# Low parts and small steps of an attention stage moved between VectorE, GpSimd, ScalarE and TensorE

## The diff under test

- The low part of the exponentials was computed by VectorE (256 columns) and GpSimd (1024 columns); GpSimd now computes all 1280.
- The low part of keys and queries was made by TensorE, which subtracted the high part in the bank by a product with a negative identity, and copied out by ScalarE. Now VectorE subtracts the high part from the bank and writes the low part, in the same slot soon after the high part.
- The null key's score is now the start value of each row maximum, so that the separate maximum is gone for all units but the first. The addition `max null` and the product `shares` go from VectorE to GpSimd; `max null` comes after the transfer of the row.
- The turned maxima stand 9 places after the negation and no longer 4 (`NGP`).
- The first normalization goes from VectorE to ScalarE; GpSimd makes its bias.
- Keys and queries of a unit are projected from 13 heads ahead (was 12).

```diff
 HOLD = 4
-NGP = 4
+NGP = 9
...
 ORDER = (("copy v",), ("take y",), ("take y",), ("scores", 0), ("max", 0), ("take y",), ("place",),
          ("project v",), ("high p",), ("place",), ("max", 1), ("place",), ("project qk",), ("slow",),
-         ("high qk",), ("scores", 1), ("scores", 2), ("place",), ("low p",), ("max", 2), ("slow",), ("slow",),
-         ("place",), ("values", 0, 1, 2), ("low qk",), ("values", 3), ("copy qk",), ("slow",), ("slow",),
-         ("place",))
+         ("high qk",), ("scores", 1), ("copy qk",), ("scores", 2), ("place",), ("low p",), ("max", 2), ("slow",),
+         ("slow",), ("place",), ("values", 0, 1, 2), ("values", 3), ("slow",), ("slow",), ("place",))
...
     def row_max(u):
-        step("max all", u)
-        mark("mfin", u, by="c_dr")
-        yield
+        if u == 0:
+            step("max all", u)
+            mark("mfin", u, by="c_dr")
+            yield
         step("max negate", u)
         mark("ng", u, by="c_dr")
         yield
-        step("max null", u)
-        mark("nm", u, by="c_dr")
         yield from pause(NGP)
         yield from take()
         step("max turn", u, free)
@@ -251,6 +242,9 @@
         release(("mrow", u))
         mark("mdma", u, by="c_mrow", n=64)
         yield
+        step("max null", u)
+        mark("nm", u, by="c_nm")
+        yield from pause(3)
         step("null exp", u)
         mark("pn", u, by="c_aj")
         yield
...
         b, g = divmod(u, 4)
+        step("shares", u)
+        mark("sh", u, by="c_sh")
...
         yield from pause(12)
-        dv("normalize")
+        dv("normalize", by="c_na")
         yield from pause(6)
...
-        at(o - 12 if u else -10, proj_qk, u, "k", 0)
-        at(o - 11 if u else -10, proj_qk, u, "k", 1)
-        at(o - 10 if u else -9, proj_qk, u, "q", 0)
-        at(o - 9, proj_qk, u, "q", 1)
+        first = o - 13 if u > 1 else o - 12
+        at(first if u else -10, proj_qk, u, "k", 0)
+        at(first + 1 if u else -10, proj_qk, u, "k", 1)
+        at(first + 2 if u else -9, proj_qk, u, "q", 0)
+        at(first + 3, proj_qk, u, "q", 1)
...
-            elif name == "low qk":
-                u, kind, pp, k = a
-                hi = KH if kind == "k" else QH
-                w.wait_ge(*at("hi", u, kind, pp))
-                e.matmul(bank_of_proj(k), NID16[:, :], hi[:, pp, :], start=False, stop=True,
-                         skip_group_check=True).then_inc(s["c_pj"], 1)
...
             elif name == "r turn":
                 b, free = a
-                w.wait_ge(*at("y", 16 * b + 15))
+                w.wait_ge(*at("sh", 4 * b + 3))
...
-            elif name == "copy qk":
-                u, kind, pp, k = a
-                lo = KL if kind == "k" else QL
-                w.wait_ge(*at("lo", u, kind, pp))
-                e.activation(lo[:, pp, :], bank_of_proj(k), ACT.Copy).then_inc(s["c_aj"], 1)
...
+            elif name == "normalize":
+                b, = a
+                w.wait_ge(*at("rs", b))
+                w.wait_ge(s_wl, 3)
+                w.wait_ge(s_wh, 3)
+                w.wait_ge(*at("uh", 0))
+                w.wait_ge(*at("ul", 0))
+                w.wait_ge(*at("wgt", 0))
+                for q in range(4):
+                    i = e.activation(X1[:, 4 * b + q, :], XA[:, b % 2, q, :], ACT.Identity, bias=SH1[:, q:q + 1],
+                                     scale=RS[:, q:q + 1])
+                i.then_inc(s["c_na"], 1)
...
+            elif name == "copy qk":
+                u, kind, pp, k = a
+                hi, lo = (KH, KL) if kind == "k" else (QH, QL)
+                w.wait_ge(*at("hi", u, kind, pp))
+                w.wait_ge(*at(kind + "dma", u - 1))
+                e.tensor_tensor(lo[:, pp, :], bank_of_proj(k), hi[:, pp, :], ALU.subtract).then_inc(s["c_dj"], 1)
             elif name == "max":
                 n, part, k, _ = a
                 u, j = divmod(n, 4)
                 ab, pp = j % 2, j // 2
                 w.wait_ge(*at("mx_pe", n, part))
                 w.wait_ge(s_const, 1)
-                w.wait_ge(*at("mfin", u - 2))
+                w.wait_ge(*at("ng", u - 2))
+                if u:
+                    w.wait_ge(*at("ns", u // 4))
+                null = 4 * (u % 4) + 2 * pp + ab
                 for q, c0 in MAX_TILES[part]:
                     width = 128 * (q + 1)
                     w.wait_ge(s["c_ttr"], n_ttr - 1)
                     e.tensor_tensor_reduce(JUNK[:, n_ttr % 2, 0:width], PS[:, 2 + k, c0:c0 + width], M0[:, 512 - width:512],
-                                           1.0, -3e38, ALU.add, ALU.max,
+                                           1.0, NS[:, u // 4 % 2, q, null:null + 1] if u else -3e38, ALU.add, ALU.max,
                                            MXV[:, u % 2, q, 2 * ab + pp:2 * ab + pp + 1]).then_inc(s["c_ttr"], 1)
                     n_ttr += 1
...
                 w.wait_ge(*at("ns", u // 4))
-                e.tensor_tensor(four(MM, u), four(MXV, u), null_of(u), ALU.max).then_inc(s["c_dr"], 1)
+                e.tensor_tensor(four(MXV, u), four(MXV, u), null_of(u), ALU.max).then_inc(s["c_dr"], 1)
             elif name == "max negate":
                 u, = a
-                w.wait_ge(*at("mfin", u))
+                w.wait_ge(*at("mx", 4 * u + 3, 2))
+                if u == 0:
+                    w.wait_ge(*at("mfin", u))
                 w.wait_ge(*at("mT", u - 2))
-                e.tensor_scalar(negated(u), MM[:, u % 2, :, :], -1.0, None, ALU.mult).then_inc(s["c_dr"], 1)
-            elif name == "max null":
-                u, = a
-                w.wait_ge(*at("ng", u))
-                w.wait_ge(*at("pn", u - 2))
-                e.tensor_tensor(four(NMD, u), negated(u).rearrange("p q (ab pp) -> p q ab pp", ab=2), null_of(u), ALU.add).then_inc(s["c_dr"], 1)
-            elif name == "low p":
-                n, = a
-                for seg in range(3):
-                    w.wait_ge(*at("exp", n, seg))
-                w.wait_ge(*at("hc", n))
-                w.wait_ge(*at("pv", n - PBUF))
-                e.tensor_tensor(PL[:, n % PBUF, 0:PSPLIT], PF[:, n % PBUF, 0:PSPLIT], PH[:, n % PBUF, 0:PSPLIT],
-                                ALU.subtract).then_inc(s["c_lc"], 1)
+                w.wait_ge(*at("nm", u - 2))
+                e.tensor_scalar(negated(u), MXV[:, u % 2, :, :], -1.0, None, ALU.mult).then_inc(s["c_dr"], 1)
...
+                w.wait_ge(*at("sh", n // 4 - 2))
...
-                if j == 3:
-                    i = e.tensor_tensor(ratios(b)[:, :, 4 * g:4 * g + 4].rearrange("p q (pp ab) -> p q pp ab", pp=2),
-                                        RD[:, u % 2, :, :].rearrange("p (pp ab) q -> p q pp ab", pp=2),
-                                        PN[:, u % 3, :, :].rearrange("p q (ab pp) -> p q pp ab", ab=2), ALU.mult)
...
+            elif name == "max null":
+                u, = a
+                w.wait_ge(*at("ng", u))
+                w.wait_ge(*at("pn", u - 2))
+                e.tensor_tensor(four(NMD, u), negated(u).rearrange("p q (ab pp) -> p q ab pp", ab=2), null_of(u), ALU.add).then_inc(s["c_nm"], 1)
+            elif name == "shares":
+                u, = a
+                b, g = divmod(u, 4)
+                w.wait_ge(*at("y", 4 * u + 3))
+                w.wait_ge(*at("rT", b - 2))
+                e.tensor_tensor(ratios(b)[:, :, 4 * g:4 * g + 4].rearrange("p q (pp ab) -> p q pp ab", pp=2),
+                                RD[:, u % 2, :, :].rearrange("p (pp ab) q -> p q pp ab", pp=2),
+                                PN[:, u % 3, :, :].rearrange("p q (ab pp) -> p q pp ab", ab=2),
+                                ALU.mult).then_inc(s["c_sh"], 1)
...
             elif name == "low p":
                 n, = a
                 for seg in range(3):
                     w.wait_ge(*at("exp", n, seg))
                 w.wait_ge(*at("hc", n))
                 w.wait_ge(*at("pv", n - PBUF))
-                e.tensor_tensor(PL[:, n % PBUF, PSPLIT:1280], PF[:, n % PBUF, PSPLIT:1280], PH[:, n % PBUF, PSPLIT:1280],
-                                ALU.subtract).then_inc(s["c_lp"], 1)
+                e.tensor_tensor(PL[:, n % PBUF, :], PF[:, n % PBUF, :], PH[:, n % PBUF, :], ALU.subtract).then_inc(s["c_lp"], 1)
...
                 e.tensor_scalar(VE[:, :], MV[:, :, 1], EPS, None, ALU.add).then_inc(s_ve0, 1)
-                w.wait_ge(s_ve0, b + 1)
-                e.tensor_tensor(RS[:, :], VE[:, :], MHALF[:, :], ALU.pow).then_inc(s["c_pg"], 1)
+                w.wait_ge(s_ve0, 2 * b + 1)
+                e.tensor_tensor(RS[:, :], VE[:, :], MHALF[:, :], ALU.pow).then_inc(s_rs0, 1)
+                e.tensor_scalar(NME[:, :], MV[:, :, 0], -1.0, None, ALU.mult).then_inc(s_ve0, 1)
+                w.wait_ge(s_rs0, b + 1)
+                w.wait_ge(s_ve0, 2 * b + 2)
+                e.tensor_tensor(SH1[:, :], NME[:, :], RS[:, :], ALU.mult).then_inc(s["c_pg"], 1)
```

More of the change, by code:

```diff
@@ L31 @@
 PBUF = 3
-PSPLIT = 256
 SCAT = 2
@@ L47 @@
```

(41 more changed lines are left out.)

## The program it belongs to

```python
x = x + attention(x);  x = layernorm(x)
# attention: 16 heads of 64, per batch of 512 tokens
q, k, v = x @ Wq, x @ Wk, x @ Wv
k, v = concat(k, null_k), concat(v, null_v)          # one more key and value for all
att = einsum('bhtd,bhsd->bhts', q, k) * exp(logit_scale) / sqrt(64)
att = where(causal, att, finfo(att.dtype).min)
y = einsum('bhts,bhsd->bhtd', softmax(att), v) @ Wo
# mixture of experts: 32 experts, the best 4 of the kept groups, 640 places each
w, idx = gate(x, wg)
xe = rows of x put at their experts' places          # (32, 640, 128)
h = silu(einsum('ecd,edh->ech', xe, w1)) * einsum('ecd,edh->ech', xe, w3)
out = einsum('ech,ehd->ecd', h, w2) * weight of the row
z = silu(x @ sw1) * (x @ sw3) @ sw2
x = layernorm(x + sum of a token's rows of out + z)
```

## Baseline

| what | before |
|---|---|
| median of 3 executions | 1123.34 us (1123.3 to 1126.13) |
| the profiled execution's own time | 1118.65 us |
| its span in the trace | 1116.5 us |
| TensorE products, busy | 896.1 us, 80% |
| VectorE busy | 744.9 us, 67% |
| ScalarE busy | 664.1 us, 59% |
| GpSimd busy | 609.8 us, 55% |

### Its profile

The page is one execution under the profiler, slowest core; times in us unless marked ns, Lnnn a source line. Parts: engine busy times, 40 slices in busy tenths (PEclk is TensorE's granted clock), DMA queues, the critical chain, the costliest instruction groups (busy, mean ns, idle before and its releaser), DMA issues.

```text
span 1116.5 us, 25910 instructions
## 1 busy us (share of the span) xinstructions
PE 896.1 (80%) x9035; PEld 656.7 (59%) x9035; DVE 744.9 (67%) x2612; ACT 664.1 (59%) x1267; POOL 609.8 (55%) x518
## 2 busy tenths in 40 slices
PE   5769999999898899999999989865666666666726
PEld 2346776677676676766767767754444555444512
DVE  3557988988998998998998999981532222221206
ACT  4467887887797797787888878751212322222314
POOL 6033444467466556557537637755316666666655
PEclk9889999999999999999999999995877977777858
DMA  5664686553343334434333424004023333333237
GB/s 149 174 213 149 186 223 163 153 134 92 75 106 94 86 91 100 108 73 112 87 94 87 115 59 115 31 2 149 27 73 110 116 92 110 98 110 90 74 125 277
DMA packets 100465, 126.21 MB, mean 113 GB/s; under 512 B 18707, under 2 KB 61162, under 8 KB 99312
## 3 DMA queue, kind: packets, MB, share of 16 engines
q1 hardware_dynamic: 91120, 107.70, 34.9%
q0 software_dynamic: 9216, 16.86, 4.8%
HBM read 33.96 MB, written 42.24 MB: 68 GB/s over the span
## 4 chain that ended last, share of the span: by engine, by line
PE 40%; DVE 20%; issue 11%; another core or an unknown queue 11%; ACT 9%; SPq 5%; DMA 5%; DVEq 0%; ACTq 0%; POOL 0%; POOLq 0%
PE PS L1074 6%; DVE JUNK L1299 4%; SPq L1730 4%; PE PS L927 4%; PE PS L896 4%; PE PS L953 3%; PE PS L950 3%; DMA Q<-QL 3%; ACT PH L1166 2%; DVE PL L1324 2%; PE PS L971 2%; PE PS L916 2%; PE PS L972 2%; PE PS L973 2%
## 5 line engine op out<-in xcount | busy, mean ns | idle before, releaser
L1623 POOL TENSOR_TENSOR PL<-PF,PH 128x1024 f16<-128x1024 f32 x128 | 275.6, 2153 | 324.7 <-ACT PH L1166 311.7
L1299 DVE CUSTOM_DVE_ANT_0 JUNK<-PS,M 128x512 f16<-128x512 f32 (+3 forms) x512 | 237.6, 485 | 53.8 <-PE PS L927 52.6
L1160 ACT ACTIVATE PF<-PS 128x512 f32<-128x512 f32 (+1 forms) x384 | 188.1, 527 | 73.8 <-PE PS L953 58.4
L1656 POOL DMA_INDIRECT y_rows<-BIG,Q x160 | 155.7, 973 | 107.1 <-ACT BIG L1213 60.1
L1166 ACT ACTIVATE PH<-PF 128x1280 f16<-128x1280 f32 x128 | 162.0, 1265 | 0.0
L927 PE MATMUL PS<-K,Q 128*128 128x512 f16 (+3 forms) x512 | 132.9, 305 | 30.0 <-DMA Q<-QL 18.8
L950 PE MATMUL PS<-Q,K 128*128 128x512 f16 (+3 forms) x512 | 151.9, 305 | 5.6 <-ACT PF L1160 5.2
L1647 POOL DMA_INDIRECT xe_rows<-PAY,DEST x128 | 127.9, 1000 | 44.3 <-issue 30.5
L953 PE MATMUL PS<-Q,K 128*128 128x512 f16 (+3 forms) x512 | 149.1, 304 | 0.0
L971 PE MATMUL PS<-VH,PH 128*128 128x65 f16 x1280 | 137.7, 195 | 13.0 <-DVE Y L1347 8.9
L973 PE MATMUL PS<-VH,PL 128*128 128x65 f16 x1280 | 137.9, 194 | 0.0
(11 more groups left out here) (220 smaller groups left out, 2075.1 us busy)
## 6 DMA issues: line engine op xcount, KB each, us to landing
K<-KH SPq DMA_DIRECT2D x128, 128.0 KB, 2.4
Q<-QH SPq DMA_DIRECT2D x128, 128.0 KB, 2.4
xe_rows<-PAY SPq DMA_DIRECT2D x20, 520.0 KB, 3.9
Q<-xe_rows SPq DMA_DIRECT2D x32, 325.0 KB
K<-KL SPq DMA_DIRECT2D x64, 128.0 KB, 2.4
Q<-QL SPq DMA_DIRECT2D x64, 128.0 KB, 2.6
y_rows<-PAY SPq DMA_DIRECT2D x16, 512.0 KB, 4.8
K<-in_L_ffn_w_dram SPq DMA_DIRECT2D x96, 64.0 KB
```

The lines of the kernel that those rows point to most:

```text
L1160: e.activation(PF[:, n % PBUF, c0:c0 + width], PS[:, k, 0:width], ACT.Exp).then_inc(s["c_exp"], 1)
L1299: e.tensor_tensor_reduce(JUNK[:, n_ttr % 2, 0:width], PS[:, 2 + k, c0:c0 + width], M0[:, 512 - width:512], 1.0, -3e38, ALU.add, ALU.max, M ...
L1623: e.tensor_tensor(PL[:, n % PBUF, PSPLIT:1280], PF[:, n % PBUF, PSPLIT:1280], PH[:, n % PBUF, PSPLIT:1280], ALU.subtract).then_inc(s["c_lp ...
L1656: e.indirect_dma_start(out=y4[:, :], out_offset=bass.IndirectOffsetOnAxis(ap=XE[:, x_ % 6, k, 128:129].bitcast(I32), axis=0), in_=OUT[:, x ...
```

## A guess before measuring

The prediction took nearly full TensorE and VectorE to bound the attention stage together, with TensorE, losing least (25 to 50 us), deciding. 1123 minus about 38 gave 1085 us, between 1064 and 1108; chance of faster by over 0.3%: 0.88.

## Measured

New time over old: 1.0042, so close to no change.

The changed kernel takes 1128.43 us in the median (1124.89 to 1131.31, 31 runs), beside 1123.3 us for the kernel before (1117.91 to 1134.1, 31 runs). The ratio is 1.0042, with a 95% interval from 1.0027 to 1.0056. The forecast was 1085 us. The profiled execution took 1130.04 us, with a span of 1128.3 us beside 1116.5 us before; these two executions differ by more than the medians do.

A forecast was written before the change was run, and what follows sets the result against it.

The forecast's parts named there:

- The sum: Whole kernel: 1123 minus about 38 is 1085 us, with the rest after 745 us unchanged.
- two full engines: Attention stage, about 60 to 745 us: TensorE busy 185.4 us and VectorE 184.0 us in a 200 us stretch.
- TensorE's term: Attention stage: 36 subtraction products gone, 14.0 us modelled in 200; half to all counted, 25 to 50 us over the stage.
- What counts is that both lose work: Attention stage: neither full engine alone, TensorE or VectorE, sets the time; TensorE, losing least, should decide.
- the forecast had 66: VectorE, attention stage: net loss of some 18.6 us of work in 200, or 66 us over the stage.
- The way to the other side: GpSimd's small steps come late; VectorE and ScalarE wait up to 2.7 us, 0.4 us more a head than saved; 1140 us.
- kept off the path: GpSimd, attention stage: near 140 us busy in 200; its low part, wanted a head later, shouldn't be on the path.

## Afterwards

### Why the prediction was wrong

The forecast was 1085 us, 3.4% faster; the kernel became 0.42% slower (ratio 1.0042, 1.0027 to 1.0056). The sum said that TensorE, which loses least of two full engines, decides, and that what it loses, taken as 38 us, comes off the time. It thereby took TensorE's idle time as fixed. Between ScalarE's first and last high-part operation TensorE's busy time fell from 633.6 to 611.6 us and its idle time rose from 59.0 to 86.7 us.

The main cause of the slower kernel is a part that the sum had at nothing, the later place of the turned maxima: undone alone, it brings the changed kernel from 1.0042 to 0.9951. A second part that it had at nothing, the start value of the reductions, costs about as much once the first is gone, some 10 us each. The rest of the miss is that the greatest part of the work taken off VectorE had not been setting the time, and that TensorE's term was too large.

**The later place of the turned maxima was not priced at all.** The forecast did not mention it. This one number (`NGP`, 9 places and not 4), with nothing else changed, made the kernel before 1.27% slower (1125.65 beside 1110.93 us, ratio 1.0092 to 1.0162). With it alone put back to 4, the changed kernel is 0.49% faster than before (ratio 0.9951, 0.9907 to 0.9996), so it decides the sign, though the interval ends just short of 1. It removes the waits that it aims at (TensorE before the turning 13.1 to 4.8 us, ScalarE 12.8 to 1.3 us). In the same run the waits for the turned Y rise from 1.0 to 9.9 us and those for the output product from 6.3 to 11.0. The generator of the maxima holds its queue while it pauses, and the small jobs share one bank; that this pushes the others into worse moments fits those waits, but was not tried by itself, and in the changed kernel the wait for the turned Y stays when the old place returns (14.1 and 13.5 us). That the place costs time is shown; by which wait is open.

**The reduction with a start value per partition was taken to cost nothing.** The forecast counted only the separate maximum that it saves (587 ns, 9 times in 200 us). But each of the 496 reductions takes some 60 ns more: 749 against 688 ns for 512 columns, 346 against 285 for 128. That is 30 us of VectorE, more than the 13.1 us that the separate maxima had cost in the attention stage. With a constant again they take 689 ns for 512 columns. With the maxima back at their old place, the constant start value brings the ratio from 0.9951 to 0.9862, about 10 us. With the later place it brings nothing that can be measured (1.0029 beside 1.0042): a cost shows only where no greater one hides it. In the better of these two kernels the turning also stands one place later, so a small part of the 10 us may be due to that.

**"What counts is that both lose work" failed for VectorE.** VectorE was 92% busy in the steady stretch and the forecast took it as a limit beside TensorE. The direct test is the kernel before with the low part of P wholly on GpSimd: VectorE's busy time falls by 67 us, and the kernel takes 1117.32 us beside 1110.93, 0.57% more. The operations taken away had been busy 116.5 us, so 50 us came back in others: the additions for NMD went from a mean of 865 to 1479 ns, and the normalizations from 602 to 943 ns. Part of the busy time was waiting in disguise. The shortest addition for NMD takes 165 ns and the median one 172 in the kernel before, the longest 2294; with the longer GpSimd operation the median is 1894. (This run also lengthens GpSimd's operation, from 2.15 to 2.62 us, so it doesn't show what less work on VectorE alone would bring.) The forecast subtracted operations at their measured mean, as if the rest of the engine would stay.

**But VectorE had no room for more.** In the changed kernel, giving back its quarter of the low part gives 1.0366, and giving back the small steps gives 1.0376. The parts hang together: the whole low part on GpSimd is worth 3.2% where the subtractions of keys and queries, 78 us in the attention stage, have come to VectorE, and costs 0.6% where they haven't. Work moved off VectorE made room for them; the one such move that was tried without them brought nothing. Over the whole change VectorE's busy time fell by 26.6 us (744.9 to 718.3); the forecast had 66.

**TensorE's term was right in kind and too large.** The forecast took half to all of the modelled time of the products that went, 25 to 50 us, and 38 for the sum. TensorE's busy time fell by 26.4 us (896.1 to 869.7). On the clock, taking the low parts of keys and queries off it is worth 0.7%, some 8 us: with that part alone undone the ratio is 1.0113 instead of 1.0042.

**GpSimd was sized right.** Its operation takes 2.62 us a head where 2.7 was forecast. The way to the other side that the forecast named, that GpSimd's small steps come late, was not what made the kernel slower: with them back on VectorE it took 1162.44 us beside 1112.63. The price that the forecast gave that way does not come out of its own terms either: 0.4 us more for each of 128 heads is 51 us, which gives 1174 us and not 1140. In the kernel with the old place, ScalarE does wait 28.6 us for GpSimd's null addition, so GpSimd is not off the path altogether. The greater lead of the projections, which the forecast passed over too, was worth 1.5% within the change.

What stays: without the later place and the start value, the rest of the change is 1.4% faster (0.9862), 15 us, where 38 were forecast. Of the missing 23 us, 12 are the size of TensorE's term (its busy time fell by 26 us in that kernel too). The other 11 lie in waits between engines none of which is full, and their cause stays open. In the 500 us from 200 to 700, the pieces of the chain of waits that no busy engine explains ("issue") add up to 109 us in that kernel, and to 37 before; GpSimd's own work, which the forecast kept off the path, has 53 us of that chain, and none before. Which hand-over of one engine to another costs most of it was not isolated.

### What to carry to other kernels

Before the work of a nearly full engine is priced, ask what its busy time is made of: a 16-element operation with a mean of 865 ns, where the median one takes 172, is mostly a wait, and it moves to the next operation of its kind. Where several engines run in step, price every part of a change by its own run, the delays and places too, since a pause meant to remove a wait can cost as much as real work (here 1.27%). A variant that saves one operation of some 0.4 us a unit and adds 60 ns to sixteen others is a loss of engine time that a row by form shows at once.

### What the runs showed of the hardware

The reduction of VectorE (a tensor added, the maximum written out) takes 58 to 61 ns more when its start value is read from SBUF per partition than when it is a constant, at each of the four widths: 346 against 285 ns for 128 columns, 476 against 418 for 256, 608 against 548 for 384, 749 against 688 for 512. The Trainium skill, "VectorE: DVE Perf Modes", section "Scalar operands", allows either form and gives no price; here the constant is the cheaper one.

A small VectorE operation can stand for the whole of a GpSimd operation. In the changed kernel one form, 16 elements a partition, takes from 175 to 2293 ns (the tile view of DF; durations are minimum, median and maximum):

```profile
L1486 DVE TENSOR_SCALAR DF<-IF x8: 175/2287/2293, 214.1 to 801.2; 128x16 f32<-128x16 f32 x8
```

One of them in the timeline of VectorE, and GpSimd's operation at the same time (start, us, engine and operation):

```profile
307.37 2.29 DVE L1486 TENSOR_SCALAR DF<-IF 128x16 f32<-128x16 f32 x1
```

```profile
307.01 2.62 POOL L1617 TENSOR_TENSOR PL<-PF,PH 128x1280 f16<-128x1280 f32 x1 [2.32 <-ACT PH L1150]
```

It ends at 309.66 us and GpSimd's at 309.63. GpSimd's own operation hardly stretches: 2116 to 2293 ns for 1024 columns before, 2603 to 2659 ns for 1280 after. The operations of VectorE that read the bank keep their time too (the subtraction for VL takes 684 ns in both kernels). The Trainium skill, "SBUF — State Buffer", section "SBUF: two separate sides", calls the port pair that the two engines share an exclusive lock, held for the whole instruction; this trace agrees, with the 2293 ns above. So a longer GpSimd operation can be a longer wait for such a VectorE operation, which is what the kernel before with the whole low part on GpSimd shows (the addition for NMD from a mean of 865 to 1479 ns).
